# Tile loads, weight pieces, splits and stores reordered around the update stage of a one-core graph and attention layer

**Profile.** How to read it: one execution, slowest core, us unless ns; L and a number is a source line. 1 busy time by engine, 2 the same in 40 slices (tenths; PEclk the granted TensorE clock), 3 DMA queues, 4 the chain that set the end, 5 groups by cost and what they waited for, 6 DMA issues and landing times. The chain is left out here.

```text
span 2505.9 us, 31977 instructions
## 1 busy us (share of the span) xinstructions
PE 2414.4 (96%) x13496; PEld 1934.7 (77%) x13496; DVE 936.9 (37%) x1528; ACT 674.6 (27%) x873; POOL 801.5 (32%) x671
## 2 busy tenths in 40 slices
PE   7999999999999999999999999989977999899998
PEld 5877777777777777788888777766765877677776
DVE  6352222111100002444445665534463753433223
ACT  2211111111111211244344443346641121222111
POOL 0037777100177740222223443424413421001001
PEclk9999999999999999999999999999998999899999
DMA  9323333322222224476677777764448532422202
GB/s 238 108 76 81 81 81 90 110 79 79 80 80 80 80 87 132 146 220 202 218 225 238 244 227 242 235 171 143 113 100 230 135 97 94 122 80 86 72 5 74
DMA packets 156645, 330.89 MB, mean 132 GB/s; under 512 B 46080, under 2 KB 83089, under 8 KB 152018
## 3 DMA queue, kind: packets, MB, share of 16 engines
q1 hardware_dynamic: 112336, 211.33, 28.7%
q0 software_dynamic: 44032, 117.21, 16.0%
q10 hardware_dynamic: 130, 0.27, 0.1%
HBM read 235.11 MB, written 93.42 MB: 131 GB/s over the span
## 5 line engine op out<-in xcount | busy, mean ns | idle before, releaser
L45 PE MATMUL p_ring<-p_whi,p_xT_hi 128*125 128x512 f32 x1760 | 704.8, 400 | 5.3 <-DVE p_wlo L425 4.3
L46 PE MATMUL p_ring<-p_wlo,p_xT_hi 128*125 128x512 f32 x1760 | 695.3, 395 | 0.0
L47 PE MATMUL p_ring<-p_whi,p_xT_lo 128*125 128x512 f32 x1760 | 694.4, 395 | 0.0
L45 PEld LDWEIGHTS p_ring<-p_whi,p_xT_hi 128*125 128x125 f32 x1760 | 327.6, 186 | 83.9 <-issue 3.9
L47 PEld LDWEIGHTS p_ring<-p_whi,p_xT_lo 128*125 128x125 f32 x1760 | 327.7, 186 | 83.4
L46 PEld LDWEIGHTS p_ring<-p_wlo,p_xT_hi 128*125 128x125 f32 x1760 | 327.3, 186 | 77.3
L483 POOL DMA_INDIRECT p_grow<-mid_y,slot_row x180 | 221.4, 1230 | 516.0 <-PE p_ps_t L856 459.7
L425 DVE TENSOR_TENSOR p_wlo<-p_raw,p_whi 128x1024 fp32r<-128x1024 f32 x104 | 127.2, 1225 | 533.2 <-ACT p_whi L421 533.2
L520 ACT ACTIVATE p_stage<-p_ring 125x512 f32<-125x512 f32 x160 | 95.7, 598 | 740.3 <-PE p_ring L47 740.3
L721 DVE SCALAR_TENSOR_TENSOR p_glo<-p_grow,slot_rc,p_ghi 128x1024 fp32r<-128x1024 f32 x180 | 230.5, 1281 | 132.9 <-ACT p_ghi L530 130.8
L530 ACT ACTIVATE p_ghi<-p_grow,slot_rc 128x1024 fp32r<-128x1024 f32 x180 | 201.1, 1145 | 263.9 <-PE p_ps_t L856 166.7
(11 more groups left out here) (210 smaller groups left out, 2742.4 us busy)
## 6 DMA issues: line engine op xcount, KB each, us to landing
p_raw<-in_w SPq DMA_DIRECT2D x25, 2048.0 KB, 9.9
mid_y<-p_stage SPq DMA_DIRECT2D x160, 240.0 KB
raw<-in_w SPq DMA_DIRECT2D x10, 2048.0 KB, 9.7
mid_tm<-p_stage SPq DMA_DIRECT2D x60, 240.0 KB
a_qk<-mid_qkT SPq DMA_DIRECT2D x20, 512.0 KB, 5.6
mid_qkT<-p_stage SPq DMA_DIRECT2D x64, 125.0 KB
a_v<-mid_tm SPq DMA_DIRECT2D x80, 64.0 KB, 2.6
mid_attnT<-a_att SPq DMA_DIRECT2D x10, 512.0 KB, 3.6
```

The costliest lines, as they stand in the source:

```text
L45: nc.tensor.matmul(out, a[0], b[0], start=first, stop=False)
L46: nc.tensor.matmul(out, a[0], b[1], start=False, stop=False)
L47: return nc.tensor.matmul(out, a[1], b[0], start=False, stop=last)
```

**Starting point.**

- time, median of 3 runs: 2509.76 us (2509.12 to 2509.91)
- profiled execution, its time: 2507.58 us
- profiled execution, its span: 2505.9 us
- TensorE busy (PE): 2414.4 us, 96%
- VectorE, ScalarE, GpSimd busy: 936.9, 674.6, 801.5 us
- mean granted TensorE clock: 0.986
- last matmul of the update stage starts: 2137.75 us
- last work of VectorE in it ends: 2140.73 us
- LSTM stage starts on all engines: 2144.4 us
- last output store issued (GpSimd): 2499.31 us

**Task.**

```python
xn = layernorm(x)
# relational graph convolution
u = xn @ root + bias
for r in range(8):
    sums = segment_sum(xn[src] * (edge_type == r), dst)
    u += (sums / max(count_r, 1)) @ weight[r]
z = concat([u, xn]) @ w_gate + b_gate
gnn = tanh(u) * z + xn * (1 - z)
# attention over the 16 heads of one node, 256 random features
q, k, v = (xn @ W + b for each)                  # as (node, head, 64)
qf, kf = relu(q @ rf.T), relu(k @ rf.T)
attn = softmax((qf @ kf.T) / 8, axis=-1)         # 16 x 16 for each node
mix = (attn @ v) @ Wo + bo
x = x + gnn + mix
# LSTM scanned over a sequence of length 1: h0 = c0 = 0
y = layernorm(x)
c = sigmoid(y @ Wi.T + bi) * tanh(y @ Wc.T + bc)
out = x + sigmoid(y @ Wo2.T + bo2) * tanh(c)
```

**Modification.** In the project stage the counting of edges begins two units later, and SyncE and VectorE read the number of rounds before their last window's work. In the attention stage TensorE's last chunk runs score, turn, and then the weighing of the turn before; the third part of u (six tiles, 3 MB) is no longer loaded there. In the update stage SyncE loads tiles 0 and 1 first, then that part of u, and then one 512 KB piece of the output weights after each of tiles 2 to 9, where it had loaded both halves (4 MB) after tile 0; the splits into high and low parts run two tiles ahead; SyncE stores x2 in place of GpSimd. In the LSTM stage ScalarE and VectorE split one weight piece, then the first turned tile, then the other three pieces and the statistics; the outputs of the second half are stored by SyncE. Four semaphores are shared between the first weight pieces and the late output stores.

```diff
     GROUPS = ((0,), (1,), (2,), (3, 4), (5, 6, 7), (8, 9))
-    TABLE_FROM, COUNT_AFTER = 22, 17
+    TABLE_FROM, COUNT_AFTER = 24, 17
     NJ = EJ // JU
...
         w_landed = [sem(f"w_landed{s}") for s in range(2)]
-        w_first = [sem(f"w_first{c}") for c in range(4)]
+        w_first = k["piece_moved"]
         bias_landed = [sem(f"bias_landed{s}") for s in range(2)]
...
                     load_first_chunk()
+            n = rounds_of(sp)
             for w in plan.ends_before(n_units):
                 store_u(w)
-            n = rounds_of(sp)
             sp.sem_inc(ov["put"], 16)
...
                                           k["qk_hi"][0][j][:, :, :].bitcast(F32), ALU.subtract).then_inc(k["a_qk_lo_ready"], 1)
+            n = rounds_of(dve)
             for w in plan.ends_before(n_units):
...
-            n = rounds_of(dve)
             dve.sem_inc(ov["sum"], 1)
...
+def load_u(sp, io, k, i):
+    a, b = U_PARTS[i]
+    u_rows = io["u"].rearrange("(t p) d -> p t d", p=TT)
+    copy_rows(sp, k["u"][:, a:b, :], u_rows[:, a:b, :], k["u_landed"][i])
 def phase_attend(nc, mem, io, k):
...
-            def load_u(i):
-                a, b = U_PARTS[i]
-                u_rows = io["u"].rearrange("(t p) d -> p t d", p=TT)
-                copy_rows(sp, u[:, a:b, :], u_rows[:, a:b, :], k["u_landed"][i])
             for stored, count in k["stored_all"]:
...
                     sp.wait_ge(qk_lo_ready, 2 * NCK)
-                    load_u(0)
-                    load_u(1)
-            load_u(2)
+                    load_u(sp, io, k, 0)
+                    load_u(sp, io, k, 1)
...
                 features(0, f)
-            for c in range(NCK):
+            for c in range(NCK - 1):
                 for b in range(4):
...
                         turn(c - 2, b)
-                    if c + 1 < NCK:
-                        features(c + 1, 2 * b)
-                        features(c + 1, 2 * b + 1)
+                    features(c + 1, 2 * b)
+                    features(c + 1, 2 * b + 1)
                     if c >= 2:
                         weigh(c - 2, b)
+            for b in range(4):
+                score(NCK - 1, b)
+                turn(TAIL - 1, b)
+                if b >= 1:
+                    weigh(TAIL - 1, b - 1)
+            weigh(TAIL - 1, 3)
             for n in range(4 * TAIL, 4 * NCK + 1):
...
                     copy_rows(sp, dst[t % 2][:, :], src, t_landed[t % 2][j])
-                if t == 0:
-                    for h in range(2):
+                if t == 1:
+                    load_u(sp, io, k, 2)
+                if t >= 2:
+                    h, c = divmod(t - 2, 4)
+                    if c == 0:
                         sp.wait_ge(w_lo, 4 * h + 4)
-                        sp.dma_start(raw[h][:, :, :], io["w"][STEP_WO + h]).then_inc(w_landed[h], 16)
+                    sp.dma_start(raw[h][:, 2 * c:2 * c + 2, :], io["w"][STEP_WO + h][:, 2 * c:2 * c + 2, :]
+                                 ).then_inc(w_landed[h], 16)
             sp.wait_ge(w_lo, 8 + 4)
             sp.dma_start(raw[0][:, :, :], io["w"][STEP_LSTM]).then_inc(k["lstm_landed"], 16)
+            for t in range(NT):
+                sp.wait_ge(x2_ready, t + 1)
+                copy_rows(sp, io["x2"][t * TT:(t + 1) * TT, :], u[:, t, :], k["x2_stored"])
...
                 load_attn(t)
-            for t in range(NT):
-                pool.wait_ge(x2_ready, t + 1)
-                pool.dma_start(io["x2"][t * TT:(t + 1) * TT, :], u[:, t, :]).then_inc(k["x2_stored"], 16)
         def split_w_hi(act, m, h):
-            act.wait_ge(w_landed[h], 16 * (m + 1))
+            act.wait_ge(w_landed[h], 16 + 64 * m)
             for c in range(4):
...
             for t in range(NT):
-                if t >= 2:
-                    high(t)
+                if t + 2 < NT:
+                    high(t + 2)
                 if t >= 2:
...
             for t in range(NT):
-                if 1 <= t < NT - 1:
-                    low(t + 1)
+                if t + 2 < NT:
+                    low(t + 2)
                 for j in range(3):
...
         out_stored = [sem(f"out_stored{s}") for s in range(4)]
+        late_stored = k["piece_moved"]
         block = ctx.enter_context(nc.Block())
+        def slot_of(v):
+            return (NT * (3 * (v // NT) + 2) + v % NT) % 4
+        def out_rows(v):
+            c, t = divmod(v, NT)
+            return io["out"][t * TT:(t + 1) * TT, c * HC:(c + 1) * HC]
+        def wait_stored(eng, v):
+            first = NT * (v // NT)
+            count = sum(1 for w in range(first, v + 1) if slot_of(w) == slot_of(v))
+            if v < NT:
+                eng.wait_ge(out_stored[slot_of(v)], 16 * count)
+            else:
+                eng.wait_ge(late_stored[slot_of(v)], 16 + 32 * count)
...
                 if t == 2:
-                    sp.wait_ge(k["x2_stored"], 16 * NT)
+                    sp.wait_ge(k["x2_stored"], 32 * NT)
                 sp.wait_ge(turned, t - 1)
...
                 load(q)
-        def slot_of(v):
-            return (NT * (3 * (v // NT) + 2) + v % NT) % 4
-        def stores_before(v):
-            return sum(1 for w in range(v) if slot_of(w) == slot_of(v))
+            for v in range(NT, 2 * NT):
+                sp.wait_ge(out_ready, v + 1)
+                copy_rows(sp, out_rows(v), pre[slot_of(v)][:, :], late_stored[slot_of(v)])
+            for s in range(4):
+                sp.wait_ge(late_stored[s], 16 + 32 * sum(1 for v in range(NT, 2 * NT) if slot_of(v) == s))
         def store(pool, v):
-            c, t = divmod(v, NT)
             pool.wait_ge(out_ready, v + 1)
-            pool.dma_start(io["out"][t * TT:(t + 1) * TT, c * HC:(c + 1) * HC], pre[slot_of(v)][:, :]
-                           ).then_inc(out_stored[slot_of(v)], 16)
+            pool.dma_start(out_rows(v), pre[slot_of(v)][:, :]).then_inc(out_stored[slot_of(v)], 16)
...
                     if v == 0:
-                        pool.wait_ge(k["x2_stored"], 16 * NT)
+                        pool.wait_ge(k["x2_stored"], 32 * NT)
                     if v >= 2:
...
                                    ).then_inc(h_landed[t % 2], 16)
-                    if v >= 1:
+                    if 1 <= v <= NT:
                         store(pool, v - 1)
-            store(pool, 2 * NT - 1)
             for s in range(4):
-                pool.wait_ge(out_stored[s], 16 * sum(1 for v in range(2 * NT) if slot_of(v) == s))
+                pool.wait_ge(out_stored[s], 16 * sum(1 for v in range(NT) if slot_of(v) == s))
+        def split_piece_hi(act, q, c):
+            act.activation(whi[q % 2][:, 2 * c:2 * c + 2, :], raw[:, 2 * c:2 * c + 2, :], ACT.Copy).then_inc(w_hi, 1)
...
             for c in range(4):
-                act.activation(whi[q % 2][:, 2 * c:2 * c + 2, :], raw[:, 2 * c:2 * c + 2, :], ACT.Copy).then_inc(w_hi, 1)
+                split_piece_hi(act, q, c)
+        def split_piece_lo(dve, q, c):
+            dve.wait_ge(w_hi, 4 * q + c + 1)
+            dve.tensor_tensor(wlo[q % 2][:, 2 * c:2 * c + 2, :], raw[:, 2 * c:2 * c + 2, :],
+                              whi[q % 2][:, 2 * c:2 * c + 2, :].bitcast(F32), ALU.subtract).then_inc(w_lo, 1)
...
             for c in range(4):
-                dve.wait_ge(w_hi, 4 * q + c + 1)
-                dve.tensor_tensor(wlo[q % 2][:, 2 * c:2 * c + 2, :], raw[:, 2 * c:2 * c + 2, :],
-                                  whi[q % 2][:, 2 * c:2 * c + 2, :].bitcast(F32), ALU.subtract).then_inc(w_lo, 1)
+                split_piece_lo(dve, q, c)
...
         def _(act):
-            split_w_hi(act, 0)
-            deviations(act, k, 1)
             def high(t):
...
+            act.wait_ge(w_landed, 16)
+            split_piece_hi(act, 0, 0)
+            act.wait_ge(k["x2_stored"], 32 * NT)
             high(0)
+            for c in range(1, 4):
+                split_piece_hi(act, 0, c)
+            deviations(act, k, 1)
             for q in range(STEPS):
...
             ch = Chain(dve, dve_step)
-            variances(dve, k, 1)
-            split_w_lo(dve, 0)
+            split_piece_lo(dve, 0, 0)
...
                         v = NT * cb + tb
-                        dve.wait_ge(out_stored[slot_of(v)], 16 * (stores_before(v) + 1))
+                        wait_stored(dve, v)
                 dve.tensor_tensor(pre[n % 4][:, :], ring[0:TT, n % 4, :], bias[q % 2][:, :], ALU.add
...
             low(0)
+            for c in range(1, 4):
+                split_piece_lo(dve, 0, c)
+            variances(dve, k, 1)
             for n in range(NT * STEPS):
...
             keep[n] = [ctx.enter_context(nc.semaphore(f"{n}{i}")) for i in range(count)]
+        keep["piece_moved"] = [ctx.enter_context(nc.semaphore(f"first_piece_landed_then_late_out_stored{c}")) for c in range(4)]
         for n in ("xn_stored", "pad_stored", "g_var_ready", "g_std_ready"):
...
```

**Forecast.** TensorE, busy for 96% of the span, was taken to bound the kernel, so only closing its holes or lifting its clock counts. The terms summed to 39 us, taken as 37 for losses: 2473 us, range 2463 to 2487.

**Outcome.** Faster: a run takes 1.5% less time than it did.

The kernel takes 2473.17 us (median of 4 runs, 2466.69 to 2474.75) against 2509.84 us for the kernel before beside it: a ratio of 0.9847, 95% interval 0.9829 to 0.9866, and 36.7 us less between the medians (the ratio is that of the runs, not of the two medians). The profiled execution took 2472.99 us with a span of 2471.2 us, against 2507.58 and 2505.9 us before. TensorE has as many matmuls (13496) and is busy for 2406.4 us (97%), 8 us less; the mean granted clock is 0.994 against 0.986.

What follows compares the result with a forecast made beforehand.

Steps and rivals of the forecast that it cites:

- losses not named: Whole kernel: new short waits and clock dips were to eat some of the 39 us, so 37 was taken.
- Why TensorE stood early in the update stage: Early update stage: two waits for a turned tile's low half, made after tile 0's late sums; all 17.5 us to go.
- What was ahead of tile 0's rows: Early update stage: 3 MB of u and 4 MB of output weights in a saturated DMA system delayed tile 0's rows.
- The size of that term: Update stage: 17.5 us of waits and 3 us for matmuls at half clock after the hole were to go.
- Attention's last chunk: Attention's last chunk: weighings waited 4.9 us for copies; with the turn put between, about 4.2 us were to go.
- Taking u's third part off the end of the attention stage: Attention's end: SyncE issuing u's rest ended the stage; 1.8 us of the 4.8 us hole were to go.
- The counting of edges, begun two units later in the project stage,: Project stage: two units more before the counting were to remove its 3.7 us wait.
- the earlier register read: Boundary after the project stage: reading the register ahead of the last window's store was to give about 1 us.
- The start of the LSTM stage: Last stage's start: about 3 us from the pause before it and 3.3 us from the first low half's wait.
- The wait of 3.3 us for the first low half: Last stage's start: the 3.3 us wait was to go, the tile coming after one weight piece instead of four.
- The end: Kernel's end: last output stores by SyncE were to land about 1.5 us sooner than GpSimd's.
- GpSimd closing its queue: Before the last stage: GpSimd closing its store queue was blamed for 3.7 us of TensorE's 6.3; about 3 us to go.

**Why the prediction was right in its time, and wrong in some of its terms.**

The forecast was 2473 us and the kernel took 2473.17. The sum behind it was 39 us, cut to 37 for losses not named; the traces show 34.7 us. Terms too large and too small met, so that the time came out to 0.2 us is in part luck.

**The main cause** is the order of the update stage's loads. Put alone into the kernel before, it took 14.4 us off (2508.51 to 2494.07 us) and cut the stage from 256.7 to 245.0 us; taken out of the changed kernel, it cost 10.3 us (2473.17 to 2483.51). The next largest part is who stores: with x2 (the update stage's result) and the late outputs stored by GpSimd again the kernel took 7.8 us more (2480.92). The parts in the project and attention stages had no run of their own; what is said of them below is read from traces.

**Why TensorE stood early in the update stage** was half right. The forecast named two reasons side by side: tile 0's rows landed late, and the low half of a turned tile, which TensorE waited for, was made behind tile 0's sums. The landing is the reason. With the half made in its old place and the loads in the new order, the kernel took 2476.02 us, not to be told from 2473.17, and the waits for the low half were 1.1 us. With the loads in their old order and the half made early, TensorE still stood 8.5 us, now for the sums that free its bank. Each of the two repairs covers part of the other: with the old loads, making the half early is worth 5.0 us of the stage (251.7 us against 256.7, single traces); with the new ones nothing that can be seen.

**What was ahead of tile 0's rows** was wrong in part. The forecast put both u's third part (3 MB) and 4 MB of weights ahead of them. With u's part alone loaded at the end of the attention stage again, VectorE began tile 0's sums 30.1 us after the stage's first product, as late as before the change (31.3 us), and with u late it was 14.9 us (in the run with the low halves made in their old place, where the landing sets it). The weights were sent after tile 0 and hardly held it up (31.2 us with both in their old places); they can hold up the tiles after it. Sent whole behind u they gave the whole gain of the stage back: 8.5 us of waiting for tile 2's sums, a stage of 256.8 us, 2485.77 us in all. By the Trainium skill, DMA: Bandwidth & Descriptors, section Queues, rings and completion order, a DMA engine takes the descriptors of one ring in their order, though a later one may finish its write before an earlier one. By that rule rows issued behind u's 3 MB on SyncE's queue are taken up only after them; the runs agree, with 30.1 against 14.9 us.

**The size of that term** failed most: 20.5 us forecast (17.5 of waits, 3 of half clock), 12.2 measured. TensorE's 17.5 us of waiting for the low half did go. But the forecast took the stage to have no other limit, and two stood behind: TensorE now waits 3.5 us for u's third part, which used to be early, and 5.8 us instead of 2.0 for the low parts of the output weights. So the waits of the stage fell by 10.2 us (19.5 to 9.3) and the other 2.0 us are faster matmuls (TensorE busy for 235.4 us of the stage against 237.4), for a forecast of 3: the wait for u was followed by a clock of 0.83 in the next 6 us.

The 3.5 us come from the loads' order: 4.4 us of it with that order alone, none where u was loaded early. The 5.8 us have more than one source. With the new order alone they were 4.0 us, with the old order and the halves made early 4.3. Ahead of them VectorE stood 2.76 us for tile 9's rows, and one of its splits of a weight took 3.42 us where the others took 1.21:

```profile
1991.41 1.20 DVE L1438 TENSOR_TENSOR g_aT_lo<-g_attn,g_aT_hi 128x1000 fp32r<-128x1000 f32 x1 [2.76 <-DMA g_z<-mid_tm]
L1388 DVE TENSOR_TENSOR g_wlo<-raw,g_whi x8: 1210/1219/3418, 1992.5 to 2008.6; 128x1024 fp32r<-128x1024 f32 x8
```

The five traces of kernels that make the halves early have such a long split, the three with the halves in their old place have none; why it is long stays open.

**Attention's last chunk**, where a transposition now stands between two weighings, was right in its mechanism as far as the traces show it: from the chunk's first score to the stage's last weighing TensorE took 32.0 us against 35.4, a gain of 3.4 for a forecast of 4.2. Two of the three waits for VectorE's copies stayed, with 2.4 of 4.9 us.

**Taking u's third part off the end of the attention stage** was to give 1.8 us; TensorE's pause ahead of the update stage, 4.8 us, became 4.0, ended by the landing of u's second part in a window (1860 to 1868 us) with the DMA engines 0.99 busy. The issue of the transfers was not the only thing that ended there.

**The counting of edges, begun two units later in the project stage,** was mis-sized the other way: 3.7 us forecast, about 5 measured. The stage's last product starts 5.4 us earlier, and 0.6 us of that stood there before the counting began. From the last transposition of the inputs to that product the six traces with the later counting took 1583.0 to 1584.8 us, the two without 1589.2 and 1589.6. Its wait had also cost the clock: between 162 and 166 us the granted clock was 0.50, TensorE's lower level of 1.2 GHz, before and is 1.00 now (first line before, second after: PE, PEld, DVE, ACT, POOL busy, granted clock, DMA share, GB/s):

```profile
162.00:166.00 4.00, 4.00 (x11) 3.20 (x12) 1.38 (x8) 0.00 (x0) 3.33 (x3) 0.50 0.07 4
162.00:166.00 4.00, 4.00 (x19) 3.17 (x18) 0.00 (x0) 0.60 (x1) 3.18 (x3) 1.00 0.32 67
```

The forecast priced that for the large hole and forgot it here. From the stage's last product to the first product of attention it took 1.3 us less (4.2 for 5.5), where the forecast had given 1 to the earlier register read; the traces do not tell that read from the rest of the boundary.

**The start of the LSTM stage** came out near its size, 5.9 us for a forecast of 6.3, but in part by luck. The pause ahead of it fell from 6.3 to 3.1 us, as forecast (3). GpSimd's last store of x2 began at 2139.70 us and landed in 3.6 us, 1.1 us before the next stage started at 2144.4; with SyncE the stage starts 1.8 us after its last store begins, before it has landed (4.0 us, median). So at this boundary waiting for the landing may be part of what GpSimd's stores cost. The wait of 3.3 us for the first low half was to go whole and fell by only 1.0, to 2.3. What made up for it was in no term: the first 16 transposes took 1.90 us against 3.57 at half clock (0.50 before, 1.00 now).

**The end** gained 3.8 us for a forecast of 1.5, and the reason given, a sooner landing, was wrong. A store of outputs lands in 2.7 us (median) in both traces, and so did the last one of GpSimd. From the end of the last store's issue to the end of the span it was 6.1 us with GpSimd and 2.4 us with SyncE, and 6.0 us with the stores put back to GpSimd. It goes with GpSimd's late stores as the pause between the stages does (6.3 us with them, 3.1 without), a cost that the forecast had named there as GpSimd closing its queue and did not apply a second time; that GpSimd's closing is what takes the time is not shown, only that it goes with its stores.

Two things stay open: the 1.0 us that the attention stage gained ahead of its last chunk, and the 1.0 us inside the LSTM stage. Ahead of attention's last chunk, from the first to the last product of the random features, six traces with the same code took 165.3 to 168.4 us, and two traces with the LSTM code of before took 343.9 and 342.9 us inside that stage, so neither is large enough to be told.

**What to carry to other kernels.**

When an engine waits for work that is queued behind another tile's rows, look at what was issued on the same queue ahead of those rows, and order the transfers by the time they are needed, in pieces small enough that the next tile's rows need not queue behind a whole weight. A wait that is removed gives back less than its length when other waits stand just behind it (17.5 us gone, 10.2 gained); ask for each moved load when its own reader needs it. Try a queue other than GpSimd's for the last stores of a stage and of the kernel; here SyncE's was worth 7.8 us.

**What the runs showed that was not expected.**

- GpSimd's stores late in a stage cost over 3 us at its end though they land as fast as others: the pause was 6.3 us with them and 3.1 without, and the end of the kernel 6.0 to 6.1 us against 2.4.
- A wait of 3.7 us cost about 5, since the matmuls after it ran at a granted clock of 0.50 for 4 us, and at 0.88 on average over the next 4. The hole of 12.7 us was followed by 0.50 too.
- A smaller load in the wrong place weighed more than a larger one: 3 MB of u ahead of tile 0 cost 8.3 us, with 4 MB of weights moved too the cost was 10.3 us; but with u out of the way the same 4 MB, whole, cost 12.6 us.
